# A new step order in a pipelined attention kernel, with the stacks written in two halves

## What was changed

The order of the step is new on all engines. The last three score chunks of a batch move to the start of the next step (stage "attended", one step behind "attend"), the product with the third key tile too ("valued"), and so does the transposition of the maxima ("peaked"). Products with v are made a quad of heads at a time. The peak stage works on single heads in three banks instead of pairs in two, spread over the whole step; the scores have two banks instead of three. The heads are renumbered and the stacks are laid out pair by pair, so that one transfer writes both halves of the model dimension of a pair in one row. The stacks are written in two halves of ten transfers each, as quads of heads end. The store of a finished batch waits for x1 itself and stands ahead of the first half. On GpSimd the scatter of the gated rows stands earlier, and the gate arithmetic has fewer instructions and runs in the route step.

```diff
-LAG = dict(project=1, values=2, peak=3, attend=4, output=5, route=6, gate=7)
+LAG = dict(project=1, values=2, valued=3, peak=3, peaked=4, attend=4, attended=5, output=5, route=6, gate=7)
...
-k_stack = [... .rearrange("p (k q n) -> p k q n", k=KD, q=PAIRS_TILE) for b in range(NB)]
-q_stack = pbufs("q_stack", [P, KD, PAIRS_TILE, 2, TOK], F32R)
+k_stack = [... .rearrange("p (q k n) -> p q k n", k=KD, q=PAIRS_TILE) for b in range(NB)]
+q_stack = pbufs("q_stack", [P, PAIRS_TILE, KD, 2, TOK], F32R)
...
 # SyncE
                 def step(st):
-                    scored = r - 2 - LAG["attend"]
-                    if looped or 0 <= scored < BATCH:
-                        sp.wait_ge(S[f"score{CHUNKS - 1}"], st.value(scored + 1))
-                    c = r - 2 - LAG["output"]
-                    if looped or 0 <= c < BATCH:
-                        if not looped:
-                            sp.wait_ge(S["x1"], c + 1)
-                        row = st.value(c)
-                        sp.dma_start(sums[...], x1[...]).then_inc(s_kept[c % NB], 16)
-                    stack_parts(st, r - 3, all_first)
-                    c = r - 1 - LAG["peak"]
+                    c = r - 2 - LAG["peaked"]
                     if looped or 0 <= c < BATCH:
                         sp.wait_ge(S["max_t"], st.value(c + 1))
                         sp.dma_start(q_stack[b][SHIFT_ROW:SHIFT_ROW + 1]..., neg_max_t[b][:]...).then_inc(s_shift[b], 16)
+                    second_half(st, r - 4, first_b)
                     if looped or r < BATCH:
                         load(st)
+                    c = r - 2 - LAG["output"]
+                    if looped or 0 <= c < BATCH:
+                        sp.wait_ge(S["x1"], st.value(c + 1))
+                        row = st.value(c)
+                        sp.dma_start(sums[...], x1[...]).then_inc(s_kept[c % NB], 16)
+                    first_half(st, r - 3, first_a)
...
+                def part(dst, src, block, p, arrived):
+                    sp.dma_start(dst[rows_of(block), p].bitcast(F32), src[p * PAIR_ROWS:(p + 1) * PAIR_ROWS].bitcast(F32)).then_inc(arrived, 16)
+                def released(st, c, quad):
+                    if st.i is not None or c >= NB:
+                        sp.wait_ge(S[f"score{3 * quad + 2}"], st.value(c - NB + 1))
+                def first_half(st, c, all_first):
+                    released(st, c, 0)
+                    sp.wait_ge(S["q_h"], row_done)
+                    part(q_stack[b], q_hl[b][:, 0], 0, 0, first)
+                    sp.wait_ge(S["q_l"], row_done)
+                    part(q_stack[b], q_hl[b][:, 1], 1, 0, stacked)
+                    sp.wait_ge(S["k_full1"], row_done)
+                    part(k_stack[b], k_h[b], 0, 0, first)
+                    released(st, c, 1)
+                    part(q_stack[b], q_hl[b][:, 0], 0, 1, first)
+                    part(k_stack[b], k_h[b], 0, 1, first)
+                    part(q_stack[b], q_hl[b][:, 1], 1, 1, stacked)
+                    sp.wait_ge(S["k_l"], row_done)
+                    part(k_stack[b], k_l[b], 2, 0, stacked)
+                    part(k_stack[b], k_l[b], 2, 1, stacked)
+                    sp.wait_ge(first, all_first)
+                    repeat(q_stack[b], 2, slice(0, 2), stacked)
+                    repeat(k_stack[b], 1, slice(0, 2), stacked)
+                def second_half(st, c, all_first):      # the same ten for pairs 2 and 3
...
 # VectorE, from peak 13 on
+                    peak(st, 13)
+                    gate_part(st)
+                    peak(st, 14)
+                    gate_total(st)
                     if st.has("output"):
                         st.after("d3_ps", "output")
                         nc.vector.tensor_tensor(row, turn[1][0:TOK, 0:D], row, ALU.add).then_inc(S["x1"], 1)
...
+                    gate_inverse(st)
+                    peak(st, 15)
+                    gate_share(st)
...
 # TensorE, the new order of a step
+                    scores(st, 9, "attended");  peak(st, 0);  xn turned;  peak(st, 1);  values(st, 2, "valued");  turn_peaks(st)
+                    scores(st, 10, "attended"); peak(st, 2);  product_v(st, 2, "attended")
+                    scores(st, 11, "attended"); xn2 turned;   peak(st, 3);  keys(st, 0, turn[0])
+                    scores(st, 0, "attend");    peak(st, 4);  q projected;  peak(st, 5)
+                    scores(st, 1, "attend");    peak(st, 6);  logits;       product_v(st, 3, "attended")
+                    scores(st, 2, "attend");    peak(st, 7);  keys(st, 1, turn[1])
+                    scores(st, 3, "attend");    peak(st, 8);  o_t turned;   peak(st, 9)
+                    scores(st, 4, "attend");    peak(st, 10); places;       product_v(st, 0, "attend")
+                    scores(st, 5, "attend");    peak(st, 11); o_n turned;   values(st, 0, "values")
+                    scores(st, 6, "attend");    peak(st, 12); wo product;   peak(st, 13)
+                    scores(st, 7, "attend");    peak(st, 14); product_v(st, 1, "attend")
+                    scores(st, 8, "attend");    peak(st, 15); values(st, 1, "values")
```

## What the kernel has to compute

```python
def attention(query, key, value, ...):               # 32 x 100 x 256, 32 x 361 x 256
    q = (query @ Wq.T + bq).reshape(b, -1, 16, 16)
    k = (key @ Wk.T + bk).reshape(b, -1, 16, 16)
    v = (value @ Wv.T + bv).reshape(b, -1, 16, 16)
    attn = softmax(einsum('bqhd,bkhd->bhqk', q, k) * 16 ** -0.5)
    out = einsum('bhqk,bkhd->bqhd', attn, v).reshape(b, -1, 256)
    return out @ Wo.T + bo

x = x + attention(layernorm(x), ctx, ctx, ...)
x2 = layernorm(x).reshape(3200, 256)
vals, idx = top_k(x2 @ router_w.T + router_b, 2)
gates = softmax(vals)
pos = rank of each (token, choice) in its expert     # running count
kept = pos < capacity                                # 500 rows for each expert
gates = where(kept, gates / (sum(gates * kept) + 1e-9), 0)
out = sum over the two choices of gate * expert(x2)  # 256 -> 1024 -> 256, gelu
x = x + out
```

## Where the time went without the edit

| | |
|---|---|
| median of three runs | 1,120.36 us |
| profiled execution | 1,114.84 us, its span 1,113.0 us |
| TensorE busy, 300 to 400 and 400 to 500 us | 99.35 us of each 100, granted clock 1.00 |
| VectorE, ScalarE and GpSimd busy, 300 to 400 us | 73.67, 66.59 and 61.31 us |
| TensorE busy, 0 to 100 and 100 to 200 us | 57.18 and 88.12 us, granted clock 0.81 and 0.91 |
| one step, from 172 peak matmuls (16 to a step) in 300 to 500 us | 18.6 us |
| TensorE's weight loads behind row maxima, 300 to 500 us | 6.0 us, 32 waits |
| first score matmuls behind the shift row, whole span | 23.5 us |
| SyncE issues a load or a store | 0.33 to 0.40 us |

### Profiler output for the unedited kernel

The page is one execution under the profiler, slowest core; times in us unless marked ns, Lnnn a source line. Parts: engine busy times, 40 slices in busy tenths (PEclk is TensorE's granted clock), DMA queues, the critical chain, the costliest instruction groups (busy, mean ns, idle before and its releaser), DMA issues. The chain is left out here.

```text
span 1113.0 us, 25390 instructions
## 1 busy us (share of the span) xinstructions
PE 997.7 (90%) x8740; PEld 840.1 (75%) x8740; DVE 680.7 (61%) x1856; ACT 603.3 (54%) x1346; POOL 552.8 (50%) x635
## 2 busy tenths in 40 slices
PE   2677969999999999999999994299999999999993
PEld 2565748788878787878787763289999999889892
DVE  3433547677777777777767666156666565665651
ACT  1444636666666666666666552145555555555551
POOL 4823345666565656565656326303454334543345
PEclk9787979999999999999999997599999999999997
DMA  4556555555555555555555620334556545555433
GB/s 130 143 155 159 157 158 123 144 132 137 131 137 131 137 132 135 131 135 134 133 137 132 187 64 25 98 109 118 159 130 155 144 117 157 137 137 154 119 62 38
DMA packets 139600, 143.32 MB, mean 129 GB/s; under 512 B 44499, under 2 KB 127367, under 8 KB 138532
## 3 DMA queue, kind: packets, MB, share of 16 engines
q1 hardware_dynamic: 108388, 127.27, 42.8%
q0 software_dynamic: 31168, 15.48, 8.8%
HBM read 60.24 MB, written 26.84 MB: 78 GB/s over the span
## 5 line engine op out<-in xcount | busy, mean ns | idle before, releaser
L627 DVE TENSOR_REDUCE neg_max<-peak_ps 100x1 f32<-100x362 f32 x512 | 259.6, 527 | 167.1 <-PE peak_ps L844 161.8
L521 ACT ACTIVATE probs<-score_ps 120x400 f32<-120x400 f32 (+1 forms) x384 | 194.5, 507 | 75.3 <-PE score_ps L828 73.3
L844 PE MATMUL peak_ps<-k_all,q_stack 96*100 96x362 f32 x512 | 204.5, 409 | 3.7 <-DVE neg_max L627 1.8
L1224 ACT ACTIVATE hidden<-hid_ps,b_sb 128x500 f32<-128x500 f32 x128 | 86.6, 677 | 160.3 <-PE hid_ps L1163 145.0
L828 PE MATMUL score_ps<-q_stack,k_all 128*120 128x200 f32 (+1 forms) x768 | 146.8, 273 | 23.5 <-DMA q_stack<-neg_max_t 23.5
L1321 POOL DMA_INDIRECT out_x<-rows_out,token x64 | 143.6, 2243 | 29.0 <-issue 29.0
L828 PEld LDWEIGHTS score_ps<-q_stack,k_all 128*120 128x120 f32 (+1 forms) x768 | 129.2, 186 | 27.1 <-issue 13.6
L864 PE MATMUL pv_ps<-probs,v_ones 120*32 120x100 f32 (+1 forms) x3072 | 146.3, 263 | 0.5 <-ACT o_t L551 0.4
L844 PEld LDWEIGHTS peak_ps<-k_all,q_stack 96*100 96x100 f32 x512 | 86.0, 168 | 50.6 <-issue 23.9
L1316 POOL TENSOR_TENSOR token_f<-spare,tags 125x4 f32<-125x4 f32 x16 | 10.5, 659 | 197.8 <-ACT rows_out L1214 193.5
L1283 DVE TENSOR_TENSOR hid_l<-hidden,hid_h 128x500 fp32r<-128x500 f32 x128 | 85.9, 672 | 33.7 <-ACT hid_h L1226 32.6
(11 more groups left out here) (148 smaller groups left out, 2175.7 us busy)
## 6 DMA issues: line engine op xcount, KB each, us to landing
x_all<-in_w SPq DMA_DIRECT2D x16, 1024.0 KB, 6.1
w_raw<-in_w SPq DMA_DIRECT2D x16, 1024.0 KB, 5.5
q_stack<-q_hl SPq DMA_DIRECT2D x256, 50.0 KB, 2.0
ctx_in<-in_ctx_t SPq DMA_DIRECT2D x32, 362.0 KB, 3.5
k_all<-k_h SPq DMA_DIRECT2D x128, 90.5 KB, 2.2
k_all<-k_l SPq DMA_DIRECT2D x128, 90.5 KB, 2.3
k_all<-k_all SPq DMA_DIRECT2D x32, 362.0 KB, 3.5
packed<-zeros SPq DMA_DIRECT2D x8, 1007.8 KB
```

Source lines behind the costliest of these rows:

```text
L521: nc.scalar.activation(probs[u % RING][0:n, :], score_ps[u % 3][0:n, 0:4 * TOK], ACT.Exp).then_inc(S[f"exp{u}"], 1)
L627: nc.vector.tensor_reduce(neg_max[st.buf("peak")][:, 2 * u + e:2 * u + e + 1], peak_ps[0:TOK, e, 0:KEYS_EVEN], AXIS_X, ALU.max, negate=Tru ...
L844: mm(peak_ps[0:TOK, e, 0:KEYS_EVEN], q_stack[b][0:PART_ROWS, t, p, e, :], k_stack[b][0:PART_ROWS, t, p, :], start=True, stop=True).then_in ...
L1224: nc.scalar.activation(hidden[f % 2][:], hid_ps[f % 2][:, 0:CAPACITY], ACT.Gelu, bias=b1_sb[p][:, f:f + 1]).then_inc(T[f"gelu{f}"], 1)
```

## Measured

Run time went up by 20.7%.

The changed kernel takes 1,351.61 us, the median of four runs (1,349.31 to 1,353.98), against 1,120.80 us before (the median of four runs, one more than in the table above): ratio 1.207, 95% interval 1.203 to 1.211. It is 231 us slower. The span of the profiled execution grew from 1,113.0 to 1,350.7 us.

A forecast was written before the change was run, and what follows sets the result against it. TensorE was taken to set the pace, with SyncE's issue order deciding. To the old time it added 59 to 76 us of idle, less some 8 us for filling and 5 us for stalls: 1,175 us, range 1,136 to 1,200.

The forecast's parts named there:

- the chain of waits: SyncE: wait for x1, then store and ten transfers (6.0 to 6.4 us), only then the shift row scores 0 needs.
- The rival: SyncE: longer-row stack transfers issue in under 0.4 us each, shift row in time, about 1,098 us; faster by over 0.5%: 0.18.
- the step that failed: TensorE's idle time over about 28 steps, added to the old time as 59 to 76 us.
- the gap: TensorE idle before scores 0, 2.1 to 2.7 us a step: 8.3 to 8.9 us needed, 6.2 us available.
- the filling: First score matmuls' wait while the stages fill: some 8 us saved, with fewer zero-filling transfers ahead of a shift row.
- what the new order saves: TensorE's short stalls behind the row maxima: 5 us saved.

The follow-up runs named there:

- the step with a gap of 0.8 us: Five of the first half's ten transfers issued ahead of the wait for x1, against the changed kernel: 1,168.37 us, one run.

## Looking back

### Why the prediction was wrong in size, though right in direction

The kernel was forecast at 1,175 us (range 1,136 to 1,200) and took 1,351.61 us, against 1,120.80 us before.

**The main cause, as the runs show it.** SyncE issues its transfers in one fixed order. In the changed kernel it waits for x1, the finished batch's rows that VectorE writes at the end of a step, then issues the store and ten stack transfers (0.63 us each), and only then the shift row, the small transfer with the maxima, for which the next score matmuls (scores 0 of a batch) wait. TensorE stood idle 4.0 us in each step and ran the next 9.7 us at half clock: a step took 25.7 us, against 18.8 us before. With only the ten transfers moved ahead of the wait for x1, the kernel took 1,132.88 us and the step 17.6 us. With only the shift row issued by ScalarE instead, it took 1,095.42 us, about 2% less than the 1,116.38 us of the kernel before beside these two runs. So the shift row's place in SyncE's order accounts for the whole loss.

**Right: the chain of waits.** The prediction named the wait for x1, the ten issues and the late shift row, and put the issues at 6.0 to 6.4 us; they took 6.3 us. The issue time of one was right too: 0.58 to 0.59 us, one every 0.63 us, although the rows were twice as long. The rival, that longer rows are issued in under 0.4 us, did not hold.

**Wrong, the step that failed: a microsecond of waiting was counted as one microsecond.** The prediction added the idle time of some 28 steps (59 to 76 us) to the old time, and its sum had no term for TensorE's clock. After the idle gap of 4.0 us the granted clock was 0.50, the 1.2 GHz level. The work from one batch's score chunk 0 to its chunk 4 took 9.7 us (400.71 to 410.44 us) there, and 5.3 us (414.07 to 419.41 us) where the clock was full, in the run named next. When 18 matmuls of constants a step kept TensorE busy through the gap, the shift row came just as late, the clock stayed at 1.00, the step took 22.0 us and the kernel 1,262.40 us: the clock cost 3.7 us a step and 89 us in all (one run). The profile before gave a warning that was not used: the granted clock was 0.81 and 0.91 in the two windows where TensorE had long waits, and 1.00 after them. The Trainium skill, "TensorE: Matmul & The Clock Gate", section "What's actually happening", describes two clock levels, 1.2 GHz for an idle array and 2.4 GHz for a busy one. The trace shows both levels, but the lower one also under work: 0.50 behind the gap of 4.0 us, for 9.7 us in which TensorE was busy, and 1.00 after that.

**Mis-sized: the gap.** TensorE's idle time a step was put at 2.1 to 2.7 us and was 4.0 us. The time between x1 and the point where TensorE needs the shift row was put at 6.2 us. It was 5.2 us, because x1 was written at 417.32 us (VectorE's addition started at 416.90 us and took 0.42 us), 0.25 us after the next step had begun on TensorE and not 1.2 us before, while the work up to scores 0 took 5.4 us instead of 5.0, 0.3 us of it a wait for GpSimd. From x1 to the start of scores 0 it took 9.2 us, not 8.3 to 8.9: 0.3 us until the store was issued, 0.4 us for the store, 6.3 us for the ten transfers and 2.1 us from the issue of the shift row to the scores, for which 1.7 us had been taken.

**Wrong sign: the filling.** 8 us were to be saved there, because fewer zero-filling transfers of 1 MB would lie ahead of a shift row. It took 59.3 us more. The first shift row left SyncE at 90.74 us, 25 us after its maxima were ready, where it had left at 58.82 us before, and scores waited 34.8 us for it. SyncE used to issue a batch's row near the end of the fourth step after that batch's load, and now does so at the start of the sixth. So a whole step of transfers more lay ahead of the first row: five zero-filling and 50 stack transfers in all, against two and 36 before. With ScalarE issuing it, the first row left at 64.79 us and the filling cost 12.3 us more than before instead of 59.3; where those 12.3 us come from stays open.

**Mis-sized: what the new order saves.** 5 us were counted for shorter waits behind maxima. With the shift row out of the way a step takes 17.6 us, against 18.8 us before, which is some 26 us over 22 steps. TensorE is busy for about 95.5 us of each 100 there, against 99.35 before, so its work in a step shrank by more, from about 18.7 to 16.8 us. The largest part is in the products with v: 24 in a row start over 0.66 us, where three groups of eight took 0.31 us each before. Four quads of that are 1.1 us a step. The rest is spread over the other matmuls. This is read from busy times and the spacing of starts; no run put the products back alone.

### What to carry to other kernels

In a queue that issues in order, ask of each transfer that another engine waits for soon what stands ahead of it, and at what time the slowest wait ahead of it ends; give the urgent small transfer a queue of its own or put it before the bulk. Price an idle gap of TensorE with the clock it leaves behind: here the step with a gap of 4.0 us was 8.1 us longer than the step without one, and the step with a gap of 0.8 us 1.3 us longer. A new order can be good and still lose by one dependency, so take that dependency away alone before the order is judged.

### What the runs showed of the hardware that was not expected

- The granted clock reads 1.00 behind a gap of 0.8 us in each step and falls to 0.50 behind one of 4.0 us. In the second case it stays there until about 410.4 us, 9.7 us after TensorE resumes at 400.71 us, though TensorE is busy for 9.69 us of that time.
- Short matmuls with v (120x32 weights, 100 columns) start 27 ns apart in a run of 24 (0.66 us), and cost 39 ns each in groups of eight between others (0.31 us), both at the full clock.
- The issue of a 6.2 KB transfer took 8.40 us of SyncE when two zero-filling transfers of 1 MB had just been issued, 1.88 and 1.96 us behind one, and 0.52 us in the median.
- The issue time of a transfer from SBUF to SBUF did not change with its rows: mostly 0.58 to 0.60 us with rows of one or of both halves of the model dimension.
